# Two heads in one row group, the rotation's sum on GpSimd, and constant matmuls in two softmax attentions

**Trace summary.** The page is one execution under the profiler, slowest core; times in us unless marked ns, Lnnn a source line. Parts: engine busy times, 40 slices in busy tenths (PEclk is TensorE's granted clock), DMA queues, the critical chain, the costliest instruction groups (busy, mean ns, idle before and its releaser), DMA issues.

```text
span 1487.5 us, 32425 instructions
## 1 busy us (share of the span) xinstructions
PE 1259.4 (85%) x11776; PEld 1007.7 (68%) x11776; DVE 949.3 (64%) x2545; ACT 745.5 (50%) x1338; POOL 607.0 (41%) x957
## 2 busy tenths in 40 slices
PE   4899999986179668999999865899969999999897
PEld 2666666655079546777777544666649999997586
DVE  3677777755358456887888558433336666666866
ACT  1355555642134234666666544688855555554332
POOL 0144444442734454665555433477750101002433
PEclk8799999986589766999999779699979999999999
DMA  8300000000122100010000000000000000000001
GB/s 272 98 2 2 2 2 2 2 1 1 48 70 78 40 24 12 9 62 2 1 2 2 2 1 1 1 2 2 2 1 2 2 2 2 2 2 1 1 22 36
DMA packets 32686, 30.25 MB, mean 20 GB/s; under 512 B 4673, under 2 KB 29329, under 8 KB 31889
## 3 DMA queue, kind: packets, MB, share of 16 engines
q1 hardware_dynamic: 30480, 23.98, 5.2%
q0 software_dynamic: 2048, 4.20, 1.0%
HBM read 17.95 MB, written 10.22 MB: 19 GB/s over the span
## 4 chain that ended last, share of the span: by engine, by line
PE 62%; DVE 12%; POOL 10%; issue 8%; ACT 4%; DMA 2%; SPq 0%; POOLq 0%; DVEq 0%; ACTq 0%
PE O L1736 8%; PE S L379 7%; PE A L333 4%; PE O L443 4%; PE O L2226 3%; PE S L1717 2%; POOL rstd L178 2%; POOL probs L814 2%; PE A L355 2%; PE S L1719 2%; PE S L1718 2%; PE S L369 2%; PE O L447 2%; PE A L356 2%; POOL X L821 2%
## 5 line engine op out<-in xcount | busy, mean ns | idle before, releaser
L238 POOL TENSOR_SCALAR_AFFINE_SELECT probs<-probs 128x512 f32<-128x512 f32 (+1 forms) x192 | 151.7, 790 | 355.1 <-ACT probs L584 355.0
L584 ACT ACTIVATE probs<-S 128x1024 f32<-128x1024 f32 x192 | 196.9, 1025 | 156.6 <-PE S L379 156.5
L696 DVE TENSOR_REDUCE nm<-S 128x4 f32<-128x1024 f32 x128 | 156.3, 1221 | 60.7 <-PE S L379 59.4
L1804 ACT ACTIVATE probs<-S,eb 128x256 f32<-128x256 f32 x256 | 107.5, 472 | 118.1 <-PE S L1719 118.1
L174 POOL TENSOR_TENSOR ve<-mv,eps 128x2 f32<-128x2 f32 x112 | 22.0, 196 | 340.4 <-DVE mv L166 340.4
L1736 PE MATMUL O<-ew,probs 128*128 128x128 f32 x1024 | 138.6, 279 | 0.3 <-ACT probs L1804 0.2
L1736 PEld LDWEIGHTS O<-ew,probs 128*128 128x128 f32 x1024 | 125.8, 192 | 5.2 <-ACT probs L1804 3.5
L379 PEld LDWEIGHTS S<-KS,QS 32*128 32x128 f32 x1024 | 75.2, 194 | 58.6 <-issue 58.6
L379 PE MATMUL S<-KS,QS 32*128 32x256 f32 (+1 forms) x1024 | 111.8, 318 | 0.0
L968 ACT ACTIVATE probs<-S 128x1024 f32<-128x1024 f32 x96 | 95.5, 1031 | 25.5 <-PE S L884 25.0
L379 PE MATMUL S<-QM,KS 32*128 32x256 f32 (+1 forms) x1024 | 105.8, 306 | 2.0 <-DVE QM L719 1.2
(11 more groups left out here) (381 smaller groups left out, 3255.6 us busy)
## 6 DMA issues: line engine op xcount, KB each, us to landing
ew<-in_w SPq DMA_DIRECT2D x2, 2048.0 KB
moe_rows<-zeros SPq DMA_DIRECT2D x1, 2944.0 KB, 11.9
probs<-moe_rows SPq DMA_DIRECT2D x23, 128.0 KB, 2.6
ew<-in_w SPq DMA_DIRECT2D x2, 1024.0 KB
out<-X SPq DMA_DIRECT2D x16, 128.0 KB, 1.8
moe_made<-ctx_sb SPq DMA_DIRECT2D x12, 128.0 KB, 1.8
moe_made<-ctxT SPq DMA_DIRECT2D x11, 128.0 KB, 1.9
probs<-in_spread SPq DMA_DIRECT2D x1, 1024.0 KB, 5.1
```

Of the source, the lines that this page charges most:

```text
L238: pool.affine_select(block, block, [[0, heads], [1, P]], ALU.is_ge, 0.0, base=0, channel_multiplier=-1)\
L584: act.activation(c.probs[:, n].rearrange("p b g l -> p b (g l)"), c.S[:, 1], ACT.Exp, scale=self.scale)\
L696: dve.tensor_reduce(c.nm[:, 1, 2 * pr:2 * pr + 2, 2 * u:2 * u + 2], c.S[:, 0].rearrange("p b (g k) -> p b g k", g=2), AX.X, ALU.max, negat ...
L1804: act.activation(w["h"][:, x % 2, j], c.S[:, x % 2, bank, col:col + L], ACT.Relu, bias=w["b1"][:, x * self.NJ + j:x * self.NJ + j + 1]).th ...
```

**Timings so far.**

| | before |
|---|---|
| median of 3 runs | 1493.78 us (1493.23 to 1501.56) |
| profiled execution, own time | 1489.47 us |
| its span | 1487.5 us |
| TensorE matmul busy | 1259.4 us (85%) |
| VectorE busy | 949.3 us (64%) |
| ScalarE busy | 745.5 us (50%) |
| GpSimd busy | 607.0 us (41%) |
| 100 to 140 us (rope attention) | PE busy 37.50 us, granted clock 1.00 |
| 700 to 740 us (latent attention) | PE busy 38.41 us, granted clock 1.00 |

**Reference program.**

```python
# x: (16, 256, 128); every sublayer: x = layernorm(x + sublayer(x)), eight sublayers
def _L0_attn_ref(x, ...):                       # NH = 16 heads of HD = 8
    q = (x @ wq_w + wq_b).reshape(b, l, NH, HD) # k and v likewise
    q = apply_rope(q, pos, 1250); k = apply_rope(k, pos, 1250)
    scores = jnp.einsum('bnqh,bnkh->bnqk', q, k) / scale
    scores = jnp.where(causal, scores, jnp.finfo(scores.dtype).min)
    attn = jax.nn.softmax(scores, axis=-1)
    ctx = jnp.einsum('bnqk,bnkh->bnqh', attn, v)
    return ctx.reshape(b, l, D) @ wo_w + wo_b
def apply_rope(...):
    return jnp.concatenate([first * cos - second * sin, second * cos + first * sin], axis=-1)
def _L1_attn_ref(x, ...):                       # the latent attention, 16 heads of 8
    q = x @ W_q
    lat = x @ W_dkv                             # 32 columns
    lat = (lat - mu) * jax.lax.rsqrt(var + LN_EPS) * ln_gamma + ln_beta
    k = lat @ W_uk; v = lat @ W_uv
    # rotation of q and k, causal softmax attention and output product as above
```

**Modification.**

- `weighted` starts the weights slice of the second head of a pair 16 columns earlier, so that its values land in rows 16 to 31 of the row group, and accumulates both heads into the same 256 columns of `O`. The number and shapes of its matmuls stay.
- `o_copy` copies 128x256 in place of 128x512, `out_transposes` makes four 128x128 transposes in place of eight, and `context` has one product over both tiles in place of two.
- `rotate`, the sum of the two rotation products, goes from VectorE to GpSimd, behind the slot's `causal`.
- `products(s, 1)` goes on VectorE from slot 0 to the end of slot 5 of the round before, ahead of slot 0's `row_max`; `context` goes ahead of `round_lo`.
- In the latent attention TensorE gets four bf16 matmuls of constants (128x256) between `x_transposes` and `latent_rows`, in rounds 0 and later.

```diff
@@ -227,6 +227,13 @@
             pool.tensor_tensor(c.xres[:], c.X[:, s], w["bo2"][:].unsqueeze(1).broadcast_to((P, T, P)), ALU.add)\
                 .then_inc(e["xres"].sem, 1)
 
+        def rotate(s):
+            pool.wait_ge(e["t12"].sem, e["t12"].at(s))
+            if s > 0:
+                pool.wait_ge(e["lo"].sem, e["lo"].at(s - 1))
+                pool.wait_ge(e["hi"].sem, e["hi"].at(s - 1))
+            pool.tensor_tensor(c.rot[:], c.t12[:, 0], c.t12[:, 1], ALU.add).then_inc(e["rot"].sem, 1)
+
         def causal(s, n):
 
             pool.wait_ge(e["probs"].sem, e["probs"].at(s, n + 1))
@@ -263,6 +270,8 @@
             for j in range(6):
                 if self.select and self.live(k):
                     causal(k, j)
+                if j == 0 and self.live(k + 2):
+                    rotate(k + 2)
                 if j == 0 and self.live(k - 1):
                     residual_rows(k - 1)
                 if j == 3 and self.kind == "latent" and self.live(k + 3):
@@ -437,16 +446,16 @@
                 pe.wait_ge(e["qm"].sem, e["qm"].at(s + 1))
             else:
                 pe.wait_ge(e["ot"].sem, e["ot"].at(s, 1))
+            V = [c.V[:, s % 3, t].rearrange("p h i -> p (h i)") for t in range(T)]
             for b in range(2):
-                r = 2 * pr + b
+                starts = [ROWS * (4 * g + 2 * pr + b) - ROWS // 2 * b for g in range(G)]
                 for g in range(G):
-                    pe.matmul(c.O[g * ROWS:(g + 1) * ROWS, 0, b * L:(b + 1) * L],
-                              c.V[:, s % 3, 0, 4 * g + r, :], c.probs[:, 3 * pr + g // 2, b, 2 * (g % 2):2 * (g % 2) + 2, :],
-                              start=True, stop=False, skip_group_check=True)
+                    pe.matmul(c.O[g * ROWS:(g + 1) * ROWS, 0, 0:L], V[0][:, starts[g]:starts[g] + ROWS],
+                              c.probs[:, 3 * pr + g // 2, b, 2 * (g % 2):2 * (g % 2) + 2, :],
+                              start=b == 0, stop=False, skip_group_check=True)
                 for g in range(G):
-                    mm = pe.matmul(c.O[g * ROWS:(g + 1) * ROWS, 0, b * L + P:(b + 1) * L],
-                                   c.V[:, s % 3, 1, 4 * g + r, :], c.probs[:, 3 * pr + 2, b, g, :],
-                                   start=False, stop=True, skip_group_check=True)
+                    mm = pe.matmul(c.O[g * ROWS:(g + 1) * ROWS, 0, P:L], V[1][:, starts[g]:starts[g] + ROWS],
+                                   c.probs[:, 3 * pr + 2, b, g, :], start=False, stop=b == 1, skip_group_check=True)
             mm.then_inc(e["pv"].sem, 1)
 
         def out_transposes(s):
@@ -458,8 +467,8 @@
             else:
                 pe.wait_ge(e["ctx"].sem, e["ctx"].at(s - 1))
             for t in range(T):
-                for r in range(G):
-                    mm = pe.transpose(c.A[:, t, r * P:(r + 1) * P], c.OT[:, r, t * P:(t + 1) * P], c.ident[:])
+                for pr in range(2):
+                    mm = pe.transpose(c.A[:, t, 0:L].rearrange("p (g a i) -> p g a i", g=G, a=2)[:, :, pr, :], c.OT[:, pr, t * P:(t + 1) * P], c.ident[:])
             mm.then_inc(e["ctx_ps"].sem, 1)
 
         def ctx_transposes(s):
@@ -500,6 +509,10 @@
                         out_transposes(k - 1)
                     if latent and self.live(k + 3):
                         x_transposes(k + 3)
+                        if k >= 0:
+                            for n in range(4):
+                                pe.matmul(c.O[:, 0, L:2 * L], c.ident_b[:], c.mask_q[:].unsqueeze(1).broadcast_to((P, T, P)),
+                                          start=True, stop=True, skip_group_check=True)
                         latent_rows(k + 3)
                 elif j == 2:
                     if self.live(k - 1):
@@ -588,7 +601,7 @@
             act.wait_ge(e["pv"].sem, e["pv"].at(s, pr + 1))
             if s > 0:
                 act.wait_ge(e["ctx_ps"].sem, e["ctx_ps"].at(s - 1))
-            act.copy(c.OT[:, 2 * pr:2 * pr + 2].rearrange("p r l -> p (r l)"), c.O[:, 0]).then_inc(e["ot"].sem, 1)
+            act.copy(c.OT[:, pr], c.O[:, 0, 0:L]).then_inc(e["ot"].sem, 1)
 
         def ctx_copy(s):
             act.wait_ge(e["ctxt_ps"].sem, e["ctxt_ps"].at(s))
@@ -674,13 +687,6 @@
                 dve.scalar_tensor_tensor(c.t12[:, sw, j, :], c.A[:, sw, j * L:(j + 1) * L], w["bqk"][:, sw, j:j + 1],
                                          c.trig[:, self.layer, sw, :], ALU.add, ALU.mult).then_inc(e["t12"].sem, 1)
 
-        def rotate(s):
-            dve.wait_ge(e["t12"].sem, e["t12"].at(s))
-            if s > 0:
-                dve.wait_ge(e["lo"].sem, e["lo"].at(s - 1))
-                dve.wait_ge(e["hi"].sem, e["hi"].at(s - 1))
-            dve.tensor_tensor(c.rot[:], c.t12[:, 0], c.t12[:, 1], ALU.add).then_inc(e["rot"].sem, 1)
-
         def round_lo(s):
             dve.wait_ge(e["hi"].sem, e["hi"].at(s))
             if s > 0:
@@ -726,14 +732,12 @@
             if s > 0:
                 dve.wait_ge(e["ctx"].sem, e["ctx"].at(s - 1))
                 dve.wait_ge(e["ctxt_ps"].sem, e["ctxt_ps"].at(s - 1))
-            dve.reciprocal(c.rinv[:], c.A[:].rearrange("p t (r g i) -> p t r g i", r=G, g=G)[:, :, :, :, HD])\
-                .then_inc(e["rinv"].sem, 1)
+            heads = c.A[:, :, 0:L].rearrange("p t (n i) -> p t n i", i=ROWS // 2)
+            rinv = c.rinv[:].rearrange("p t a b -> p t (a b)")
+            dve.reciprocal(rinv, heads[:, :, :, HD]).then_inc(e["rinv"].sem, 1)
             dve.wait_ge(e["rinv"].sem, e["rinv"].at(s))
-            for t in range(T):
-                sums = c.A[:, t].rearrange("p (r g i) -> p r g i", r=G, g=G)[:, :, :, 0:HD]
-                out = c.ctx_sb[:, t, :].rearrange("p (g r d) -> p r g d", g=G, r=G)
-                dve.tensor_tensor(out, sums, c.rinv[:, t].unsqueeze(3).broadcast_to((P, G, G, HD)), ALU.mult)\
-                    .then_inc(e["ctx"].sem, 1)
+            dve.tensor_tensor(c.ctx_sb[:].rearrange("p t (n d) -> p t n d", d=HD), heads[:, :, :, 0:HD],
+                              rinv.unsqueeze(3).broadcast_to((P, T, NH, HD)), ALU.mult).then_inc(e["ctx"].sem, T)
 
         def residual(s):
             dve.wait_ge(e["out_ps"].sem, e["out_ps"].at(s))
@@ -753,14 +757,12 @@
                 if self.live(s):
                     row_max(s, n)
                 if j == 0:
-                    if self.live(k + 2):
-                        products(k + 2, 1)
-                        rotate(k + 2)
+                    pass
                 elif j == 1:
+                    if self.live(k - 1):
+                        context(k - 1)
                     if self.live(k + 2):
                         round_lo(k + 2)
-                    if self.live(k - 1):
-                        context(k - 1)
                 elif j == 2:
                     if latent and self.live(k + 3):
                         latent_stats(k + 3)
@@ -775,6 +777,7 @@
                         add_max(k + 1)
                     if self.live(k + 3):
                         products(k + 3, 0)
+                        products(k + 3, 1)
                 if self.experts_after and k >= B - 1:
                     self.experts_after.dve_early(dve, j if k == B - 1 else 6 + j)
                 if self.experts_first:
```

**Outcome.** The kernel now needs 0.89% more time.

| | before | after |
|---|---|---|
| median of 9 runs | 1497.22 us (1483.71 to 1501.56) | 1508.99 us (1502.26 to 1513.61) |
| profiled execution, own time | 1489.47 us | 1510.85 us |
| its span | 1487.5 us | 1507.9 us |
| VectorE busy | 949.3 us | 923.3 us |
| GpSimd busy | 607.0 us | 647.4 us |

The ratio after to before is 1.0089 with a 95% interval of 1.0062 to 1.0117: slower by a little under 1% (the medians alone, 11.8 us apart, give 1.0079). The forecast was 1496 us with a range up to 1508 us, so the measured median lies 1 us above the range.

What follows compares the result with a forecast made beforehand. TensorE was taken to bound the round in both attentions (busy 37.5 of 40 us). -1.4 us (rope) and +7 us (latent) gave about +6 us at most, shorter ends some 3 us back: 1496 us, range 1478 to 1508 us.

Steps and rivals of the forecast that it cites:

- The product ahead of the row maximum, 0.65 us later: VectorE, both attentions: the moved 0.87 us product delays the row maximum, so TensorE's next scores start about 0.65 us later.
- Rope attention, 0.65 us later and 0.75 us earlier, -0.1 us a round: Rope rounds: scores 0.65 us later against 0.75 us earlier, about -0.1 us a round, -1.4 us over 14 full rounds.
- Latent attention, +0.5 us a round, +7 us: Latent rounds: row transposes' copy and latent product follow the rounding, so the 0.65 us is not repaid; 14 full rounds.
- The constant matmuls cost nothing: TensorE, latent attention: the constant matmuls fall into the wait for the copy that ends at 688.0, at no cost.
- The sum on GpSimd, 1.4 us and hidden: GpSimd: the sum takes twice the 0.72 us of a 128x256 sum, about 1.4 us, and starts early enough to stay hidden.
- Shorter ends give some 3 us back: Edges of both attention stages: shorter ends return some 3 us of the about +6 us at most.
- Idle TensorE losing its clock: Both attentions pay 0.65 us and idle TensorE loses clock for a round: 20 + 10 us, 1524 us; over 1% slower, 0.13.

**Why the prediction was wrong.**

The main cause of the slower time is one line's place on VectorE: the rotation's second product, 0.87 us, was put ahead of the row maximum that releases TensorE's next scores. It costs 0.6 us in every steady round of both attentions. With that product alone moved, the kernel took 1511.9 us against 1492.6 us before (ratio 1.0173), its rounds 0.60 and 0.61 us longer; with it put back in the changed kernel, the ratio to the kernel before fell from 1.0089 to 1.0004. In the rope attention the halved transposes and the earlier context more than covered this (18.13 to 17.93 us a round; 17.32 us with the product put back), in the latent attention nothing did (18.26 to 18.88 us). The second cause is the place of the rotation's sum on GpSimd, about 7 us once, between the experts and the latent attention.

The forecast had the first cause and missed the second. It added -1.4 us in the rope attention, +7 us in the latent one and -3 us for shorter ends. The step that failed is the last: the ends as a whole did not get shorter, and the filling of the latent attention got 7 us longer, because the sum on GpSimd, taken as hidden, was not hidden there.

Point by point:

- **The product ahead of the row maximum, 0.65 us later: right.** TensorE's new wait was 0.55 us, and the rounds grew by 0.60 and 0.61 us with the product alone moved.
- **Rope attention, 0.65 us later and 0.75 us earlier, -0.1 us a round: right.** With the product put back and all else as changed, the round was 0.81 us shorter than before (18.13 to 17.32 us), and the whole change made it 0.20 us shorter. Twelve steady rounds took 217.9 us in both profiles of the kernel before and 215.2 and 216.3 us in those of the changed one. No run took the halved transposes and the earlier context apart.
- **Latent attention, +0.5 us a round, +7 us: the sum right in part by luck.** The round grew by 0.62 us, the full delay. The forecast gave part of it back without a row to show what would repay it; the chain there (scores, exponential, high part's rounding, copy of the row transposes, latent product) passes it on whole, from 6.81 to 7.42 us behind the rounding of queries. But it counted 14 rounds where 12 are steady, and these went from 219.8 and 219.9 us to 227.3 and 227.1 us: +7.4 us.
- **The constant matmuls cost nothing: right.** They fill what the halved transposes freed there (1.09 to 0.66 us), and TensorE still waits 0.65 us for the copy behind them, as it did before; with the product put back the latent round was 18.25 us with all of them in. The granted clock was 1.00 in the steady rounds without them too, so no gain from them shows in the rounds.
- **The sum on GpSimd, 1.4 us and hidden: right in the steady rounds, wrong in the filling ones.** It takes 1.26 us against 0.69 us on VectorE, and with the sum alone moved the rounds stayed at 18.13 and 18.26 us. But the forecast looked at a steady round alone. Before round 0 of the latent attention, while its pipeline of sequences fills, GpSimd also issues the gathers that bring in the experts' rows, in program order with the sum. The sum waits there for products which VectorE makes late (2.08 and 4.80 us with the sum alone moved), and gathers that could have gone out wait behind it. The stretch from the experts' last matmul to the first latent rounding of queries took 64.5 to 64.9 us with the sum on VectorE, 71.5 to 72.5 us with the sum on GpSimd (four profiles of three kernels, with and without the moved product), and 65.4 us with the sum on GpSimd but behind the gathers of its slot.
- **Shorter ends give some 3 us back: this is the term that failed.** From the last steady latent round to the end of the program the kernel before took 678.5 and 674.3 us in its two profiles, the changed one 677.0 and 675.9 us: no difference. Cut at the last rounding of queries instead, what follows looks 3.2 us shorter and the two rounds ahead of it 3.3 us longer; these two rounds took 30.8 us, at a granted clock of 1.00, in the kernel with the sum behind the gathers, where the changed kernel, with the same instructions there, took 37.2 and 36.1 us at 0.77 and 0.81. The filling of the latent attention got 7.0 us longer up to its first rounding and 1.5 us shorter from there to the second (24.1 and 23.4 us before, 21.8 and 22.8 us after). So the ends made about +5.6 us where the sum had -3 us.
- **Idle TensorE losing its clock**, the priced way to a slower end, did not come to pass in the steady rounds: the granted clock over them was 1.00 before and after (0.99 over the twelve rope rounds of the second profile after). In the last two rounds of an attention it was mostly lower (0.77 to 0.95 in the profiles of the two kernels) and varied from one execution to the next.

With the measured -2.1 us (rope), +7.4 us (latent) and +5.6 us (ends) the sum is +10.9 us, where the forecast had +2.6 us. The medians differ by 11.8 us and the ratio says 13 us. An agreement so close is in part luck: the time up to the second rope rounding and the stretch from the last steady rope round to the experts vary by 5.5 and 7.2 us between two profiles of the kernel before, and differ by 2.1 us each between the means of the two kernels.

The Trainium skill, in "GPSIMD Engine Reference", section "Engine selection", says that a two-input elementwise operation takes about twice as long on GpSimd as on VectorE; here it is 1.26 against 0.69 us, 1.8 times. The same page's "Key points" names GpSimd as the only engine that can issue an indirect DMA, and in this trace every gather stands on POOL. By that rule the gathers could not have stood on another queue, so it is the sum that has to give way: behind the gathers it cost the stretch no more than 0.9 us.

With the product put back, the rope rounds gained 0.8 us each over the kernel before (217.9 to 207.8 us over the twelve), and yet the time only came level with it (1490.9 against 1492.6 us, ratio 1.0004). Part of that gain went into the longer filling: its stretch behind the experts was 72.5 us, and up to the second latent rounding it was still 2.4 us longer than before. Where the rest went is not shown. A kernel with the product put back and the sum behind the gathers was not run.

**What to carry to other kernels.**

An operation moved ahead of the one that releases the bottleneck engine delays it by its own length, less the slack that the releaser had: here 0.87 us less 0.22 us (in the kernel before the row maximum ended at 203.76 us and TensorE was ready for the scores at 203.98), and the rounds grew by 0.6 us. Look up that slack in each stage that shares the code, and what else the change brings there: both attentions paid the 0.6 us, and only one had a gain of 0.8 us beside it. When work moves to another engine, read that engine's list in the filling rounds too. An operation that waits there holds up whatever stands behind it in the list, and here the gathers stood behind a sum that waited. GpSimd's 41% of busy time said nothing of this.

When two traces are cut at events, check that a gain in one stretch is not a loss in the next: the 3 us that the program's last part seemed to gain stood as 3 us more in the two rounds ahead of the cut.

**What the runs showed of the hardware.**

The granted clock in a stretch of short TensorE work differs between executions of one and the same kernel. Between the last rope rounding of queries and the first expert matmul the kernel before had a mean granted clock of 0.58 and needed 98.4 us in one execution, and 0.52 and 105.6 us in another; TensorE was busy for 40.7 and 48.5 us of them with the same matmuls. That is 7 us, over half of what the change cost, so one profile of each kernel would have put it down to the change. Cutting several profiles at the same events told them apart: the stretch behind the experts repeated to 0.4 us for each of the two kernels, this one did not for the kernel before.

The same holds of the last two rounds of an attention. The rope attention is one and the same code in the changed kernel and in the one with the sum behind the latent attention's gathers, and its last two rounds took 35.2 and 33.9 us at mean granted clocks of 0.85 and 0.90 in two executions of the first, and 30.9 us at 1.00 in one of the second.
